# Picking an expert's scale by a register on ScalarE and VectorE instead of from tables over the tiles

### What is the reference?

```python
# x: 4096 x 512; 8 experts of width 256, 2 experts for each token; a shared expert of width 512
scores = softmax((x @ wt.T + repeat(g @ wg.T)) / 2)
topk_w, topk_idx = top_k(scores, 2)
topk_w = topk_w / (topk_w.sum(-1) + 1e-20)
gp = leaky(einsum('th,ehm->etm', x, w_gate))        # slope 0.01
up = einsum('th,ehm->etm', x, w_up)
y_all = einsum('etm,emh->eth', gp * up, w_down)
y = (y_all[topk_idx, token] * topk_w).sum(1)
p = leaky(x @ sw_gate) * (x @ sw_up) @ sw_down
out = x + y + p
```

### What does the change do?

The two tables shrink from one column for each tile to one for each expert. The mask over tiles and the products and sums with it are gone; in their place one scaling and one copy of 8 columns. In the tile loop ScalarE and VectorE each read the expert's number of the tile from `tile_exp` into a register, and the scale operand of the gate eviction, of the up product and of `y_scale` is addressed with it. Before, these addresses were constants in the instructions.

```diff
@@ -168,8 +168,8 @@
         inv = sb("inv", [P, CHUNKS + 1])
         x_squares = sb("x_squares", [P, NG])
         inv_sh = sb("inv_sh", [P, 2])
-        inv_gu = sb("inv_gu", [P, TILES])
-        inv_dn = sb("inv_dn", [P, TILES])
+        inv_gu = sb("inv_gu", [P, NE])
+        inv_dn = sb("inv_dn", [P, NE])
         h_sq = sb("h_sq", [P, U])
         h_exp = sb("h_exp", [P, U], I32)
         h_scale = sb("h_scale", [P, U])
@@ -700,11 +700,14 @@
                     for i in range(1, R):
                         x_high_e(i)
 
-            def gate_out(i, b, first=False):
+            def expert(i):
+                return nc.scalar.value_load(tile_exp[0:1, bass.ds(i, 1)], min_val=0, max_val=NE - 1)
+
+            def gate_out(i, b, e, first=False):
                 act.wait_ge(eg_mm, i + 1)
                 if not first:
                     act.wait_ge(hsq_ok, i - 1)
-                A(ge[:, b % 2, :], ps_gu[b][:, 0:M], C, scale=inv_gu[:, bass.ds(i, 1)]).then_inc(eg_ok, 1)
+                A(ge[:, b % 2, :], ps_gu[b][:, 0:M], C, scale=inv_gu[:, bass.ds(e, 1)]).then_inc(eg_ok, 1)
 
             def h_square(i, b):
                 act.wait_ge(eh_ok, i + 1)
@@ -727,7 +730,7 @@
                 static = isinstance(j, int)
                 for b in range(LAST if last else U):
                     i = j * U + b
-                    gate_out(i, b, first=static and i < 2)
+                    gate_out(i, b, expert(i), first=static and i < 2)
                     if i + X_AHEAD < TILES:
                         x_high_e(i + X_AHEAD)
                     h_square(i, b)
@@ -933,21 +936,10 @@
                 then(V.tensor_scalar(tile_f[:, :], tile_f[:, :], float(NE - 1), None, ALU.min))
                 V.tensor_copy(tile_exp[:, :], tile_f[0:1, :]).then_inc(route_ok, 1)
 
-            def tile_hots():
-                tb = [P, TILES, NE]
-                then(V.tensor_tensor(tile_cmp[:, :, :], cst[:, C_IOTA:C_IOTA + NE].unsqueeze(1).to_broadcast(tb),
-                                     tile_f[:, :].unsqueeze(2).to_broadcast(tb), ALU.is_equal))
-
-            def tile_scales(down):
-                tb = [P, TILES, NE]
-                prod = area1[:, 1024:1024 + TILES * NE].rearrange("p (t e) -> p t e", e=NE)
-                src, dst = inv[:, FIRST_E + down:CHUNKS:2], (inv_gu, inv_dn)[down]
+            def expert_scales():
                 dve.wait_ge(scale_ok, 4)
-                then(V.tensor_tensor(prod, tile_cmp[:, :, :], src.unsqueeze(1).to_broadcast(tb), ALU.mult))
-                then(V.tensor_reduce(dst[:, :], prod, AX.X, ALU.add))
-                if not down:
-                    V.tensor_scalar(inv_gu[:, :], inv_gu[:, :], inv[:, X:X + 1], None, ALU.mult).then_inc(tiles_ok, 1)
-
+                then(V.tensor_scalar(inv_gu[:, :], inv[:, FIRST_E:CHUNKS:2], inv[:, X:X + 1], None, ALU.mult))
+                V.tensor_copy(inv_dn[:, :], inv[:, FIRST_E + 1:CHUNKS:2]).then_inc(tiles_ok, 1)
 
             def pairs(v, shape):
                 return v.rearrange("p (c j) -> p c j", j=2).unsqueeze(2).to_broadcast(shape)
@@ -1026,11 +1018,9 @@
                     for n in LOW_B[s]:
                         chunk_low(n)
                     if s == 3 * KS + 1:
-                        tile_hots()
                         rows_out(2)
                     if s == 3 * KS + 2:
-                        tile_scales(1)
-                        tile_scales(0)
+                        expert_scales()
                         x_low_e(0, 0)
                 if g == 0:
                     positions()
@@ -1049,14 +1039,17 @@
                     chunk_scales(FIRST_SUM, CHUNKS, 4)
             dve.wait_ge(tiles_ok, 1)
 
-            def expert_h(i, b, first):
+            def expert(i):
+                return nc.vector.value_load(tile_exp[0:1, bass.ds(i, 1)], min_val=0, max_val=NE - 1)
+
+            def expert_h(i, b, e, first):
                 g, h = ge[:, b % 2, :], he[:, b % 2, :]
                 dve.wait_ge(eg_ok, i + 1)
                 V.scalar_tensor_tensor(g, g, SLOPE, g, ALU.mult, ALU.max).then_inc(elg_ok, 1)
                 dve.wait_ge(elg_ok, i + 1)
                 if not first:
                     dve.wait_ge(ehlo_ok, i - 1)
-                V.scalar_tensor_tensor(h, ps_gu[b][:, M:2 * M], inv_gu[:, bass.ds(i, 1)], g, ALU.mult, ALU.mult
+                V.scalar_tensor_tensor(h, ps_gu[b][:, M:2 * M], inv_gu[:, bass.ds(e, 1)], g, ALU.mult, ALU.mult
                                        ).then_inc(eh_ok, 1)
                 if i + X_AHEAD < TILES:
                     x_low_e(i + X_AHEAD, b)
@@ -1070,7 +1063,7 @@
                 V.tensor_scalar(h_inv[:, c].bitcast(I32), h_exp[:, c], TWO23, 50 * TWO23, ALU.mult, ALU.add
                                 ).then_inc(hinv_ok, 1)
                 dve.wait_ge(hinv_ok, i + 1)
-                V.tensor_tensor(y_scale[:, c], h_inv[:, c], inv_dn[:, bass.ds(i, 1)], ALU.mult).then_inc(yscale_ok, 1)
+                V.tensor_tensor(y_scale[:, c], h_inv[:, c], inv_dn[:, bass.ds(e, 1)], ALU.mult).then_inc(yscale_ok, 1)
                 dve.wait_ge(hscale_ok, i + 1)
                 dve.wait_ge(ehhi_ok, i + 1)
                 V.scalar_tensor_tensor(hrow[:, b % 2, 1, :], h, h_scale[:, c], hrow[:, b % 2, 0, :], ALU.mult, ALU.subtract
@@ -1080,7 +1073,7 @@
                 b = i % U
                 if i >= U:
                     dve.wait_ge(ey_ok, i - AHEAD)
-                expert_h(i, b, i < 2)
+                expert_h(i, b, expert(i), i < 2)
                 if i == 0:
                     rows_out(EARLY - 1)
                 loaded = i - SPLIT_LAG
@@ -1097,7 +1090,7 @@
             for b in range(LAST):
                 i = TILES - LAST + b
                 dve.wait_ge(ey_ok, i - AHEAD)
-                expert_h(i, b, False)
+                expert_h(i, b, expert(i), False)
 
             def combine(rows, c, q, b, turns):
                 dve.wait_ge(yg_in[b], turns * 32)
```

### Where does the old version spend its time?

One profiled execution on the slowest core, in us unless ns is written; L12 is line 12 of the kernel. 1 busy time (PEld: TensorE's weight loads), 2 busy tenths in 40 slices (PEclk: granted clock), 3 DMA queues, 4 the chain that ended last, 5 costly groups with the idle time before them and its releaser, 6 DMA issues.

```text
span 586.1 us, 9625 instructions
## 1 busy us (share of the span) xinstructions
PE 568.5 (97%) x2594; PEld 280.3 (48%) x2594; DVE 412.4 (70%) x911; ACT 309.3 (53%) x595; POOL 172.5 (29%) x247
## 2 busy tenths in 40 slices
PE   5899999999999999999999999999999999999997
PEld 1224746556473444444434444444444465655646
DVE  2588788777887676667566666666664278797976
ACT  2667858243535676677676666666655221122220
POOL 0000000000344233323233322333200388776850
PEclk9999999999999999999999999999999999999999
DMA  8999949835638999999999999999993677989792
GB/s 284 401 385 377 334 144 323 286 109 181 229 83 186 245 264 252 262 260 263 228 251 247 259 210 232 247 233 261 237 203 100 231 235 232 369 314 349 239 328 82
DMA packets 176545, 145.86 MB, mean 249 GB/s; under 512 B 119728, under 2 KB 136112, under 8 KB 176496
## 3 DMA queue, kind: packets, MB, share of 16 engines
q1 hardware_dynamic: 165696, 109.85, 70.1%
q0 software_dynamic: 10800, 35.40, 20.3%
HBM read 89.24 MB, written 28.05 MB: 200 GB/s over the span
## 4 chain that ended last, share of the span: by engine, by line
PE 49%; DMA 14%; DVE 13%; SPq 9%; POOL 6%; ACT 5%; issue 4%; DVEq 0%; POOLq 0%; ACTq 0%
PE bank L1248 16%; PE bank L1182 14%; PE bank L1264 9%; PE bank L1197 6%; POOL wexp L575 5%; DMA htx<-in_xT 3%; SPq L448 3%; SPq L441 3%; PE bank L1161 2%; DMA wexp<-in_xT 2%; DVE wexp L806 2%; DMA htx<-in_w_up 2%; DMA htx<-gs_t 2%; DMA area<-in_w_up 1%; DVE gs_t L976 1%
## 5 line engine op out<-in xcount | busy, mean ns | idle before, releaser
L1264 PE MATMUL bank<-wexp,htx 128*128 x426 | 103.3, 379 | 2.9 <-issue 1.8
L1248 PE MATMUL bank<-wexp,xb 128*128 x432 | 99.0, 379 | 0.7 <-issue 0.7
L1248 PE MATMUL bank<-wexp,area 128*128 x420 | 96.4, 379 | 0.0
L1182 PE MATMUL bank<-xb,swgu 128*128 128x512 f16 x384 | 83.7, 379 | 0.4 <-DVE xb L853 0.4
L536 POOL COPY idx_e<-slot_tok 128x1 int32<-128x1 int32 x71 | 14.8, 209 | 235.1 <-DVE xb L988 119.4
L1182 PE MATMUL bank<-htx,swgu 128*128 128x512 f16 x384 | 83.7, 379 | 0.0
L540 POOL DMA_INDIRECT area<-in_x,idx_e x71 | 72.4, 1019 | 13.9 <-POOL idx_e L536 10.8
L575 POOL DMA_INDIRECT wexp<-slot_rows,idx_c x64 | 70.6, 1104 | 18.4 <-issue 11.6
L1264 PEld LDWEIGHTS bank<-wexp,htx 128*128 128x128 f16 x426 | 41.0, 98 | 55.1 <-issue 7.1
L1248 PEld LDWEIGHTS bank<-wexp,xb 128*128 128x128 f16 x432 | 41.7, 98 | 53.1 <-issue 4.0
L1248 PEld LDWEIGHTS bank<-wexp,area 128*128 128x128 f16 x420 | 40.8, 98 | 50.0 <-issue 1.5
(11 more groups left out here) (157 smaller groups left out, 687.4 us busy)
## 6 DMA issues: line engine op xcount, KB each, us to landing
slot_rows<-area SPq DMA_DIRECT2D x71, 256.0 KB, 3.6
htx<-in_xT SPq DMA_DIRECT2D x5, 1024.0 KB, 10.2
wexp<-in_w_gate SPq DMA_DIRECT2D x9, 512.0 KB, 8.8
wexp<-in_w_up SPq DMA_DIRECT2D x9, 512.0 KB, 9.6
area<-in_w_down SPq DMA_DIRECT2D x9, 512.0 KB, 5.8
wexp<-in_xT SPq DMA_DIRECT2D x4, 1024.0 KB, 13.9
acc<-in_xT SPq DMA_DIRECT2D x4, 1024.0 KB, 9.2
acc<-in_x SPq DMA_DIRECT2D x4, 1024.0 KB, 5.8
```

The source lines that it names most:

```text
L1182: last = mm(ps[b][:, :], swgu[:, which, wp, k, m * P:(m + 1) * P], xhl[:, xp, k, :], start=n == 0, stop=n == 3 * KH - 1)
L1248: last = mm(ps_gu[b][:, :], xts[b][:, xp * KH + k, :], w, start=n == 0, stop=n == 3 * KH - 1)
L1264: last = mm(ps_y[b][:, :], hts[:, b, hp * KM + m, :], w, start=n == 0, stop=n == 3 * KM - 1)
```

### What were the times without the change?

| | kernel before |
|---|---|
| time, median of 3 | 591.4 us |
| profiled execution, its own time | 587.91 us |
| its span in the profile | 586.1 us |
| TensorE busy (matmul) | 568.5 us, 97% |
| VectorE busy | 412.4 us, 70% |
| ScalarE busy | 309.3 us, 53% |
| GpSimd busy | 172.5 us, 29% |
| granted TensorE clock | 0.999 |

### Faster or slower?

Change in run time: +1.0%.

| | before | changed |
|---|---|---|
| time, median | 591.3 us (588.34 to 592.91, 4 runs) | 596.91 us (593.9 to 599.85, 4 runs) |
| ratio to before, 95% interval | | 1.0104 [1.0066, 1.0142] |
| the same pair on another occasion | 589.53 us (587.09 to 596.59, 13 runs) | 593.79 us (591.11 to 599.04, 10 runs) |
| its ratio | | 1.0067 [1.0023, 1.0112] |
| profiled execution, its own time | 587.91 us | 593.9 us |

The change makes the kernel slower by 0.7 to 1.0%; the predicted range ended at 594.8 us. VectorE has less to do and the kernel takes longer. Every ratio in this document leaves out the runs that lay over 1.5% above the fastest run of their kernel: 596.59 us here, and further down 597.94 us of the kernel before and 595.25 us of the one without registers.

The account below looks back on a forecast made before the run. TensorE was taken to bound the stretch acted on; minus 0.7 to 1.5 us for removed table work plus 0 to 1 us for register loads gave about minus 0.4 us, so 591.0 us, range 589.0 to 594.8.

Parts of the forecast that it names:

- each engine has half a microsecond spare and the tail of its last operation still runs: Tile loop, ScalarE and VectorE: queued slack mostly hides the added register loads; 0 to 1 us reaches TensorE at loop start.
- The price of a load: Tile loop: no row times loads on ScalarE or VectorE; TensorE's two a tile hide behind queued work there.
- the sum: Whole kernel: minus 0.7 to 1.5 us for removed table work, plus 0 to 1 us for loads, about minus 0.4 us.
- The gain: VectorE table work before the tile loop: its removal ends TensorE's 0.7 us ht_early wait and gives 0.7 to 1.5 us.
- The way to the other side: ScalarE-VectorE loop outgrows TensorE's tile: 0.1 to 0.2 us a tile, 7 to 14 us, about 602 us; slower: chance 0.23.

### Why was the prediction wrong?

The forecast was 591.0 us, a small gain if anything, with 594.8 us as the upper end; measured were 596.91 and, on another occasion, 593.79 us, 0.7 to 1.0% slower than before.

- **Main cause.** The register loads on ScalarE and VectorE, with the addresses made from them, stand inside the loop in which the two engines hand each tile back and forth. They lengthen the first free interval of that loop from 2.91 to 3.27 us a tile, and the later ones from 2.96 to between 3.34 and 3.55. With the registers taken out and all else of the change kept the kernel took 589.7 us (ratio 0.9985); with every load made twice it took 613.82 us (1.0389); with the same loads moved one tile ahead, to where each engine still has a long operation running, 591.16 us (0.9988).

- **The step that failed: "each engine has half a microsecond spare and the tail of its last operation still runs", so 0 to 1 us would reach TensorE.** The idle time was read rightly, 0.52 us a tile ahead of the gate eviction, and partly it does hide the load. It was taken for unused room, and it was a reserve. TensorE's tile takes 3.89 us, and the loop could run a tile in 2.96: after a late transfer or a weight piece that needs 0.72 us on ScalarE and 0.75 us on VectorE it caught up by 0.93 us a tile. Now it catches up by 0.34 to 0.55. More often TensorE then arrives at the down product before the transposed rows do: from 230 to 400 us it waited 3.5 us in 5 waits in one execution and 2.0 us in 2 in another, in place of 0.7 us in one. From 350 to 410 us, where no piece of weights or of x comes between the tiles, it is busy 60.00 of 60 us in both kernels and nothing is lost. An average of the idle time can't show that; the free interval against TensorE's pace does.

- **The price of a load was put at nothing visible, from TensorE.** The prediction said that no row times a load on ScalarE or VectorE, and argued from TensorE, which makes two loads a tile and is busy 60.00 of 60 us. The trace of the kernel before does time TensorE's: 376 ns by the median, and 151 and 18 ns for the two register instructions behind it, 0.55 us together. In the changed kernel the three take 0.55 us on ScalarE and 0.54 us on VectorE. The idle time of 0.52 us a tile was no longer than that. The gate eviction starts 0.40 us after the start of the operation ahead of it (the one that makes the high fp16 part of the previous tile) without a load, 0.68 us with one and 1.23 us with two, in the pairs picked from the timelines (0.40, 0.72 and 1.30 us by the medians). The first is half hidden; the second, with nothing left to hide it, costs 0.55 us on ScalarE and 0.77 us in the loop (4.04 less 3.27). The Trainium skill, page "Advanced Engine Details and Errata", section "Engine Queue Depths", gives ScalarE and VectorE queues of 8 instructions and TensorE 64. The trace agrees so far as TensorE's loads cost it nothing visible and the others' do; no run here shows the depths or that they are the reason. The Trainium skill, page "DMA: Bandwidth & Descriptors", section "Latency and other measured facts", has a floor of about 600 ns for a tensor load. The trace doesn't agree: half of the changed kernel's load records on ScalarE are at most 377 ns long, the shortest 273 ns, and the measurement decides.

- **Left out of the sum: the register in the address.** On VectorE the operations addressed by it start later: 6.1 us of idle time over 43 tiles ahead of the up product in place of 1.5, 0.11 us each, and 5.3 in place of 1.5 ahead of y_scale, 0.09 us each. On ScalarE the gate eviction comes 0.09 us later with the register address than with the load alone (0.64 us behind the high part in the run with load and address on ScalarE only, 0.55 with the loads and constant addresses). With the loads kept and constant addresses VectorE's idle times are back at 1.5 us, and the kernel took 591.32 us (0.9989): the loads by themselves leave the first interval at 3.16 us, and what they cost in time lies below the noise. So the loads alone show no loss, the addresses show none once the loads are a tile early, and it takes both in place. How the 0.7 to 1.0% divide between them isn't shown, nor at what reserve the loss begins. With load and address on ScalarE alone the kernel took 590.31 us (0.9977); on VectorE alone they weren't tried.

- **The gain was mis-sized.** I put 0.7 to 1.5 us on the removal of the tables. The wait for ht_early shrank by 0.4 us in one execution and not at all in another (0.7 before, then 0.3 and 1.0 us). TensorE began the loop 0.69 us earlier, though VectorE was ready 4 us earlier. Behind that it is idle longer, 3.9 us without registers against 2.6 before (60 less 56.12 and 57.40, from 170 to 230 us, one profiled execution each). The removal alone measures 0.9985 [0.9944, 1.0026], which is no gain that can be told from zero.

- **The way to the other side** was named with the right place and too simple a condition: 7 to 14 us if the loop becomes longer than TensorE's tile. At 3.34 to 3.55 us it doesn't, and 4 to 6 us were lost all the same. At 4.04 us, with two loads, it does: (4.04 - 3.89) x 71 = 11 us are due from that first interval, and 24 us were lost. Further on the short intervals are 4.00 to 4.28 us, so the loop alone may cost more than 11 us; what the disturbances add isn't separated.

- **The clock is not the cause.** At a granted clock of 0.999 to 1.000 the kernel before took 587.09 to 588.30 us and the changed one 591.11 to 592.41.

Still open: why the transfers come late when they do. I haven't separated the issue of the transposes from their landing. That the smaller reserve turns disturbances into waits is read from the traces and fits the run with two loads; no run changed the disturbances alone.

### What carries over to other kernels?

Compare the free-running interval of a helper loop, read where it is catching up, with the pace of the engine that sets the time; the difference is what absorbs late transfers, and spending about half of it, from 0.93 to between 0.34 and 0.55 us a tile, cost 0.7 to 1.0% here although the loop never became the longest. Before putting a register load on another engine, read the duration of the loads that the kernel already makes, with their register instructions. A register load on an engine with little queued behind it belongs behind that engine's longest operation, an iteration early, not ahead of the operation that the others wait for. Taking work off an engine that isn't on the path, as the tables here, pays for nothing that is put into the loop in exchange.

### What did the runs show of the hardware?

- A load of one number from SBUF into a register took 273 to 811 ns on ScalarE (median 377), 298 to 1132 on VectorE (327) and 297 to 1482 on TensorE (433) in the changed kernel. The two register instructions behind it took 152 and 18 ns on ScalarE, 190 and 23 on VectorE. Together this is 0.55 us. A second load with nothing to hide it delayed ScalarE's eviction by 0.55 us and lengthened the loop over both engines by 0.77 us. The page's busy times and counts leave them out; the page shows them as "issue" or as idle time without a releaser, and the trace's records by source line give their durations.
- A scale operand addressed by a register has an address instruction ahead of it, 46 ns at VectorE's up product, 40 at y_scale and 37 on ScalarE, and delays VectorE's operation by 0.09 to 0.11 us. The operation itself doesn't become longer: 483 ns in place of 484 at the up product, and the gate eviction's median over all 71 tiles is 474 ns in both kernels.
- In one profiled execution of the changed kernel a wait of 2.23 us near 195 us was followed by TensorE at the granted clock 0.50 from 196 to 198 us, 1.2 GHz, and its windows there are:

```profile
194.00:196.00 2.00, 0.89 (x4) 0.41 (x5) 0.60 (x2) 0.88 (x2) 0.91 (x1) 0.96 1.43 191
196.00:198.00 2.00, 2.00 (x6) 0.73 (x5) 1.65 (x5) 1.41 (x5) 0.01 (x1) 0.50 1.06 232
198.00:200.00 2.00, 2.00 (x8) 0.73 (x6) 0.86 (x4) 0.79 (x2) 1.15 (x2) 0.69 1.09 312
```

  TensorE's busy time over the whole execution is 1.8 us longer than before (570.3 against 568.5), which is of that size. The other execution of the same kernel, at 1.00 in the loop, had a busy time of 569.1 us and took 591.1 us; so the clock adds to the time where it falls, and isn't needed for the loss. The run without registers has 0.97 from 170 to 230 us as well, and took 589.97 us in that execution.
